# The square roots of a gated recurrence on GpSimd instead of ScalarE

### What is the reference?

```python
# block 1: gated linear recurrence (the change is here)
r = sigmoid(x @ Wa.T + ba);  i = sigmoid(x @ Wx.T + bx)
a = exp(-8 * softplus(-Lam) * r)
u = sqrt(1 - a ** 2) * (i * x)
h[t] = a[t] * h[t-1] + u[t]          # scan over the tokens
x = layernorm(x + h)
# block 2: 8 experts (hidden 128 to 512), top 2 by a router, plus a shared expert
h = x @ down_w + down_b
logits = x @ router_w + router_b - 1e-7 * cost
out = sum_k gate_k * (gelu(gelu(h masked by expert) @ w1 + b1) @ w2 + b2) + 0.1 * shared(h)
x = layernorm(x + out @ up_w + up_b + gelu(x) @ core_w + core_b)
# block 3: linear attention with decay, 16 heads;  block 4: gated feed-forward with a Hadamard transform
x = layernorm(x + decay_attention(x));  x = layernorm(x + fwht(silu(x @ W1.T) * (x @ W3.T)) @ W2.T)
```

### What does the change do?

Both square roots (`root(0)` and `root(1)`) leave ScalarE's program. GpSimd now computes them as `square_a ** 0.5` with a broadcast tile of 0.5; `root(0)` stands behind the scaling of the shared expert's second weights, and `root(1)` behind the first half's reciprocal root. The first transfer of the start block now holds x and all of WA (384 KB in place of 256 KB), the second all of WX (256 KB in place of 384 KB). The output-bias product uses another bank, the logits of the first half use the bank that it had and stand before the first expert product. TensorE gets one dummy of 128 columns more at the start, and three dummies (one of 512 columns, two of 128) ahead of the transposition of the first normalized half (`to_channels(0, x1_tok, ...)`); the two dummies inside the first gate products now stand between the WA and the WX products.

```diff
--- before.py
+++ after.py
@@ -34,7 +34,7 @@
 OUTS = E + 1
 
 ROUTE, R_SHIFT, R_DIFF = 19, 2, 15
-POOL_ONE = 4
+POOL_ONE = 5
 HAD_STEPS = 3
 EPS = 1e-5
 DEN_MIN = 1e-6
@@ -60,7 +60,6 @@
 
 X0 = _cols(CT * P)
 WA = _cols(CT * D)
-WA_MID = WA + CT * P
 WX = _cols(CT * D)
 X1_COLS = _cols(CT * P)
 CST = _cols(CCOLS)
@@ -125,7 +124,7 @@
         c4 = sb("four_softplus", [P, CT])
         ser = sb("softplus_work", [P, 8, CT])
         attn_decay = sb("attn_decay", [P, CT])
-        neg_half, eps = sb("neg_half", [P, 1]), sb("eps", [P, 1])
+        neg_half, half, eps = sb("neg_half", [P, 1]), sb("half", [P, CT]), sb("eps", [P, 1])
 
         bias_uc, bias_r = sb("bias_up_core", [P, D]), sb("bias_router", [P, E])
         sw2_tenth = sb("shared_w2_tenth", [P, L])
@@ -161,7 +160,7 @@
         idle_bank = outs[1]
         qkv_bank = [[turn[0], upto, turn[1]], [outs[1], turn[0], outs[0]]]
         first_bank = [ring[n % 3] if n < MORE else (ring + outs)[(n - MORE) % 5] for n in range(HALVES * NT)]
-        logit_bank = [upto, turn[1]]
+        logit_bank = [turn[1], turn[1]]
         attn_bank = [ring[2], outs[1]]
         ident = cst[:, C_ID:C_ID + P]
 
@@ -188,8 +187,8 @@
             sem = ctx.enter_context(nc.semaphore(name))
             return [Signal(name, 1, sem, h * PER.get(name, 1)) for h in range(HALVES)]
 
-        vec_loaded, x0_wa_loaded, wa_wx_loaded, x1_cst_loaded, bias_loaded = (
-            S(n, 16) for n in ("vec_loaded", "x0_wa_loaded", "wa_wx_loaded", "x1_cst_loaded", "bias_loaded"))
+        vec_loaded, x0_wa_loaded, wx_loaded, x1_cst_loaded, bias_loaded = (
+            S(n, 16) for n in ("vec_loaded", "x0_wa_loaded", "wx_loaded", "x1_cst_loaded", "bias_loaded"))
         dense_loaded, w2a_loaded, w2b_loaded, ew2a_loaded, ew2b_loaded, ew1a_loaded, ew1b_loaded, core_loaded, attn_loaded, w1_loaded, w3_loaded = (
             S(n, 16) for n in ("dense_loaded", "w2a_loaded", "w2b_loaded", "ew2a_loaded", "ew2b_loaded", "ew1a_loaded", "ew1b_loaded", "core_loaded", "attn_loaded", "w1_loaded", "w3_loaded"))
         out_stored = S("out_stored", 16)
@@ -245,8 +244,8 @@
                 sp.dma_start(w[:, lo:hi], weights[:, lo - START_COLS:hi - START_COLS]).then_inc(signal.sem, 16)
 
             sp.dma_start(vec[:], vectors).then_inc(vec_loaded.sem, 16)
-            load_start(X0, WA_MID, x0_wa_loaded)
-            load_start(WA_MID, X1_COLS, wa_wx_loaded)
+            load_start(X0, WX, x0_wa_loaded)
+            load_start(WX, X1_COLS, wx_loaded)
             load_start(X1_COLS, START_COLS, x1_cst_loaded)
             sp.dma_start(bias_part[:], bias_rows).then_inc(bias_loaded.sem, 16)
             load(W2, W2 + FT * D // 2, w2a_loaded)
@@ -273,10 +272,10 @@
                     loaded = x1_cst_loaded if h else x0_wa_loaded
                     pe.wait_ge(loaded.sem, 16)
                 base, signal = ((WA, r_z), (WX, i_z))[g]
+                if h == 0 and g == 1:
+                    keep_warm(2, P)
+                    pe.wait_ge(wx_loaded.sem, 16)
                 for c in range(CT):
-                    if h == 0 and g == 0 and c == 1:
-                        keep_warm(2, P)
-                        pe.wait_ge(wa_wx_loaded.sem, 16)
                     for kt in range(CT):
                         col = base + (c * CT + kt) * P
                         last = pe.matmul(gate_out(h, g, c), w[:, col:col + P], x[h][:, kt, :],
@@ -291,8 +290,7 @@
             def output_bias():
                 pe.wait_ge(bias_loaded.sem, 16)
                 pe.wait_ge(ones_ready.sem, ones_ready.nth())
-                pe.wait_ge(r_tanh[1].sem, r_tanh[1].nth(CT - 1))
-                pe.matmul(turn[1][:, 0:D], ones[:], bias_part[0:2, L:L + D], start=True, stop=True).then_inc(uc_z.sem, 1)
+                pe.matmul(outs[1][:, 0:D], ones[:], bias_part[0:2, L:L + D], start=True, stop=True).then_inc(uc_z.sem, 1)
 
             def hadamard(q):
 
@@ -318,7 +316,7 @@
             def idle(lo, hi):
 
                 if lo == 0:
-                    pe.wait_ge(bias_loaded.sem, 16)
+                    pe.wait_ge(uc_ready.sem, uc_ready.nth())
                     pe.matmul(idle_bank[:, 0:L], cst[0:E + 1, C_ROWS:C_ROWS + P], bias_part[:, 0:L], start=True, stop=False)
                     pe.wait_ge(b1_ready.sem, b1_ready.nth())
                     pe.wait_ge(ew2a_loaded.sem, 16)
@@ -337,7 +335,7 @@
                 if h == 0:
                     pe.wait_ge(x1_cst_loaded.sem, 16)
                 if h:
-                    pe.wait_ge(uc_ready.sem, uc_ready.nth())
+                    pe.wait_ge(route[0].sem, route[0].nth(0))
                 pe.wait_ge(y_ready[h].sem, y_ready[h].nth())
                 for c in range(CT):
                     last = pe.transpose(turn[h][:, c * P:(c + 1) * P], y[:, c, at(h)], ident)
@@ -358,7 +356,7 @@
                 last.then_inc(down_z[h].sem, 1)
 
             def logits(h):
-                freed, i = (h_ready[1], 0) if h else (i_tanh[1], CT - 1)
+                freed, i = (h_ready[1], 0) if h else (r_tanh[1], CT - 1)
                 pe.wait_ge(freed.sem, freed.nth(i))
                 for kt in range(CT):
 
@@ -430,7 +428,7 @@
                 pe.wait_ge(g1_ready[h].sem, g1_ready[h].nth())
                 pe.wait_ge(core_loaded.sem, 16)
 
-                freed, i = (k_ready[0], 0) if h else (route[0], 0)
+                freed, i = (k_ready[0], 0) if h else (i_tanh[1], CT - 1)
                 pe.wait_ge(freed.sem, freed.nth(i))
                 for kt in range(CT):
                     pe.matmul(upto[:, 0:D], g1_t[h][:, kt, :], w[:, CORE + kt * D:CORE + (kt + 1) * D], start=kt == 0, stop=False)
@@ -520,7 +518,7 @@
 
             pe.wait_ge(warm_ready.sem, warm_ready.nth())
             keep_warm(1)
-            keep_warm(4, P)
+            keep_warm(5, P)
             gate_products(0, 0)
             gate_products(0, 1)
             gate_products(1, 0)
@@ -531,12 +529,13 @@
             turn_y(0)
             hadamard(2)
             hadamard(3)
+            keep_warm(1)
+            keep_warm(2, P)
             to_channels(0, x1_tok, x1_ready, x1_turn)
             output_bias()
             down(0)
-            first(0, 0)
             logits(0)
-            for i in range(1, 4):
+            for i in range(4):
                 first(0, i)
             idle(0, 20)
             second(0, 0)
@@ -690,10 +689,6 @@
                 b = g * CT + c
                 act.activation(dst[:, c, at(h)], gate_out(h, g, c), ACT.Tanh, bias=half_b[:, b:b + 1], scale=0.5).then_inc(done[h].sem, 1)
 
-            def root(h):
-                act.wait_ge(a_w[h].sem, a_w[h].nth())
-                act.activation(root_a[:, :, at(h)], sq_a[:, :, at(h)], ACT.Sqrt).then_inc(a_root[h].sem, 1)
-
             def root_table():
                 act.wait_ge(eps_ready.sem, eps_ready.nth())
                 load_table(ACT.Sqrt, eps)
@@ -764,12 +759,10 @@
             tanhs(0)
             gate(0, 1, 0)
             gate(0, 1, 1)
-            root(0)
             gate(1, 0, 0)
             gate(1, 0, 1)
             tanhs(1)
             had_copy(0)
-            root(1)
             load_table(ACT.Gelu)
             had_copy(1)
             gate(1, 1, 0)
@@ -1111,7 +1104,7 @@
 
             def bias_copy():
                 dve.wait_ge(uc_z.sem, uc_z.nth())
-                dve.tensor_copy(bias_uc[:], turn[1][:, 0:D]).then_inc(uc_ready.sem, 1)
+                dve.tensor_copy(bias_uc[:], outs[1][:, 0:D]).then_inc(uc_ready.sem, 1)
 
             def router_bias():
                 dve.wait_ge(x1_cst_loaded.sem, 16)
@@ -1223,6 +1216,10 @@
 
         @block.gpsimd
         def _(pool):
+            def root(h):
+                pool.wait_ge(a_w[h].sem, a_w[h].nth())
+                pool.tensor_tensor(root_a[:, :, at(h)], sq_a[:, :, at(h)], half[:, :].unsqueeze(2).broadcast_to([P, CT, P]), ALU.pow).then_inc(a_root[h].sem, 1)
+
             def rstd(i, h):
                 pool.wait_ge(ln_var[i][h].sem, ln_var[i][h].nth())
                 pool.tensor_tensor(rs[h][:, i, 1:2], rs[h][:, i, 0:1], neg_half[:, :], ALU.pow).then_inc(ln_rstd[i][h].sem, 1)
@@ -1245,6 +1242,7 @@
                 n[0] += 1
 
             link(pool.memset(neg_half[:, :], -0.5))
+            link(pool.memset(half[:, :], 0.5))
             pool.memset(eps[:, :], EPS).then_inc(eps_ready.sem, 1)
             pool.memset(ones[:], 1.0).then_inc(ones_ready.sem, 1)
             pool.memset(b1_spread[:], 0.0).then_inc(spread_zero.sem, 1)
@@ -1254,7 +1252,9 @@
                 link(pool.memset(rest_tok[h][:, E:E + 1], 1.0))
             pool.wait_ge(dense_loaded.sem, 16)
             pool.tensor_scalar(sw2_tenth[:], w[:, SW2:SW2 + L], 0.1, None, ALU.mult).then_inc(sw2_ready.sem, 1)
+            root(0)
             rstd(0, 0)
+            root(1)
             x1_plus_bias(0)
             rstd(0, 1)
             rstd(1, 0)
```

### What does the profiler show before the change?

How to read it: one execution, slowest core, us unless ns; L and a number is a source line. 1 busy time by engine, 2 the same in 40 slices (tenths; PEclk the granted TensorE clock), 3 DMA queues, 4 the chain that set the end, 5 groups by cost and what they waited for, 6 DMA issues and landing times.

```text
span 89.1 us, 1598 instructions; the slowest of 8 cores (85.7 to 89.1 us)
## 1 busy us (share of the span) xinstructions
PE 80.0 (90%) x560; PEld 69.5 (78%) x560; DVE 57.5 (65%) x201; ACT 39.4 (44%) x112; POOL 8.9 (10%) x24
## 2 busy tenths in 40 slices
PE   5987999279999999999999997999999999999920
PEld 3766933258889999978998986799999879899900
DVE  0471587797893584866999848277495877745350
ACT  6213998985216467669970101224304021222710
POOL 6000002230000010002000034011003021000000
PEclk9999999995559999999999999999999999999997
DMA  0989999999999600000000000000000000100001
GB/s 9 219 158 287 285 314 347 327 314 339 320 342 339 261 4 0 0 7 0 0 0 0 0 0 0 7 4 0 0 0 0 7 0 0 59 0 0 0 0 59
DMA packets 2473, 8.93 MB, mean 100 GB/s; under 512 B 409, under 2 KB 674, under 8 KB 2082
## 3 DMA queue, kind: packets, MB, share of 16 engines
q1 hardware_dynamic: 2466, 8.84, 32.1%
HBM read 8.57 MB, written 0.26 MB: 99 GB/s over the span
## 4 chain that ended last, share of the span: by engine, by line
PE 60%; DVE 17%; ACT 10%; DMA 6%; issue 2%; SPq 1%; POOL 1%; DVEq 0%
PE bank L505 16%; PE bank L418 9%; PE bank L517 8%; PE bank L393 7%; DMA weights_sb<-in_start 6%; PE bank L459 3%; ACT L695 3%; PE bank L331 3%; DVE weights_sb L1082 3%; PE bank L492 3%; DVE mixture L960 2%; PE bank L436 2%; PE bank L349 2%; ACT L675 1%; PE bank L467 1%
## 5 line engine op out<-in xcount | busy, mean ns | idle before, releaser
L723 ACT ACTIVATE expert_hidden<-bank,vectors_sb 128x128 f32<-128x128 f32 x42 | 13.1, 373 | 8.7 <-PE bank L393 8.4
L505 PE MATMUL bank<-x_turned,weights_sb 128*128 128x128 f32 x128 | 15.8, 276 | 0.0
L505 PEld LDWEIGHTS bank<-x_turned,weights_sb 128*128 128x128 f32 x128 | 15.5, 192 | 0.5 <-ACT x_turned L671 0.2
L393 PE MATMUL bank<-gelu_h,weights_sb 128*128 128x128 f32 x84 | 13.7, 293 | 0.5 <-ACT gelu_h L714 0.5
L418 PE MATMUL bank<-weights_sb,expert_hidden 128*128 128x128 f32 x80 | 13.3, 287 | 0.5 <-DVE mixture L960 0.5
L393 PEld LDWEIGHTS bank<-gelu_h,weights_sb 128*128 128x128 f32 x84 | 12.2, 206 | 0.8 <-ACT gelu_h L714 0.6
L418 PEld LDWEIGHTS bank<-weights_sb,expert_hidden 128*128 128x128 f32 x80 | 11.3, 198 | 1.3 <-issue 1.1
L751 ACT ACTIVATE expert_hidden<-bank 128x128 f32<-128x128 f32 x16 | 4.2, 275 | 12.8 <-PE bank L505 12.8
L517 PE MATMUL bank<-weights_sb,expert_hidden 128*128 128x256 f32 x32 | 8.4, 383 | 0.0
L1016 DVE SCALAR_TENSOR_TENSOR expert_hidden<-expert_hidden,bank 128x128 f32<-128x128 f32 x16 | 4.5, 282 | 4.8 <-ACT expert_hidden L751 4.7
L1228 POOL TENSOR_TENSOR ln_rstd<-ln_rstd,neg_half 128x1 f32<-128x1 f32 x7 | 3.9, 551 | 35.4 <-DVE ln_rstd L888 35.4
(11 more groups left out here) (152 smaller groups left out, 115.0 us busy)
## 6 DMA issues: line engine op xcount, KB each, us to landing
weights_sb<-in_weights SPq DMA_DIRECT2D x3, 1024.0 KB, 20.1
weights_sb<-in_weights SPq DMA_DIRECT2D x4, 512.0 KB, 9.7
weights_sb<-in_weights SPq DMA_DIRECT2D x2, 768.0 KB, 13.5
weights_sb<-in_start SPq DMA_DIRECT2D x1, 400.0 KB, 6.8
weights_sb<-in_start SPq DMA_DIRECT2D x1, 384.0 KB, 5.2
weights_sb<-in_weights SPq DMA_DIRECT2D x1, 384.0 KB, 14.8
weights_sb<-in_weights SPq DMA_DIRECT2D x1, 264.0 KB, 10.0
weights_sb<-in_start SPq DMA_DIRECT2D x1, 256.0 KB, 3.5
```

Source lines behind the costliest of these rows:

```text
L393: pe.matmul(first_bank[n][:, 0:P], w[:, col:col + P], h_gelu[h][:], start=True, stop=True).then_inc(hid_z[h].sem, 1)
L505: last = pe.matmul(in_ring(h, j)[:, g * P:(g + 1) * P], w[:, col:col + P], x3_t[h][:, kt, :], start=kt == 0, stop=kt == CT - 1)
L723: act.activation(hid[h][:, t, :], first_bank[h * NT + t][:, 0:P], ACT.Gelu, bias=b).then_inc(hid_ready[h].sem, 1)
```

### How fast was the old version?

| | |
|---|---|
| time, median of 2 runs | 90.18 us (89.78 to 90.58) |
| time of the profiled execution | 90.84 us |
| its span on the slowest core | 89.1 us (all cores 85.7 to 89.1) |
| TensorE matmul busy | 80.0 us, 90% |
| VectorE busy | 57.5 us, 65% |
| ScalarE busy | 39.4 us, 44% |
| GpSimd busy | 8.9 us, 10% |
| mean granted TensorE clock, cores 0 to 7 | 0.978, 0.994, 0.955, 1.000, 0.980, 0.980, 0.980, 0.981 |

### What did the forecast say?

The prediction took one chain to bound the kernel, from the first half's root through VectorE to the first expert product. Root 5.5 us later, nothing given back: 90.2 + 5.5 is 95.7 us; predicted 95.6 us, range 93.0 to 101.0.

### Did it help?

New time over old: 1.898, so slower.

The kernel with the change takes 171.68 us (median of 11 runs, 171.44 to 178.28) beside 90.65 us before (median of 10 runs, 89.78 to 91.38). The ratio is 1.898, 95% interval 1.891 to 1.905: 81.0 us slower.

What follows compares the result with a forecast made beforehand.

Steps and rivals of the forecast that it cites:

- the price of the power: GpSimd's power over 256 columns for the first root: 0.8 us as a floor, 2.3 us as likeliest.
- some 10 ns a column: Dear case for GpSimd's power over 256 columns: at that price for each column it would take 3 us.
- The sum: First root ends at 14.56 + 2.3 = 16.9 in place of 11.4 us, 5.5 us later; 90.2 + 5.5 is 95.7 us.
- The place behind the dense transfer: GpSimd's first root waits behind the shared-weight scaling, which needs the dense weights, so it starts at 14.56 us, not 9.79.
- nothing behind the root gives time back: From first root to first expert product: the 5.5 us delay stays, since the product follows at the same distance.
- the 7.9 us from the root to that product: Before the change the root ended at 11.42 us and the first expert product began at 19.33; the distance was to stay.
- The clock: TensorE's low clock, 0.55 over 6 us: dummies and free ScalarE might save at most 2.7 us; longer wait, so nothing counted.
- The strongest way to "not slower": Power at the addition's price (3.9 us later), dummies holding the clock (2.7 us back), normalization not queuing behind ScalarE: 90.9 us.

### Why was the prediction wrong?

The prediction was slower, at 95.6 us and at most 101.0; the time is 171.68 us, beside 90.65 before.

**The main cause.** The power of 0.5 on GpSimd takes 0.159 us a column, which is 41.17 us for the 256 columns of one root; the root on ScalarE took 0.42 us, and 1.28 us for its table. Both powers stand where VectorE waits for them, 44.5 and 35.3 us, and TensorE waits behind VectorE. With the two roots put back on ScalarE and all else of the change kept, the kernel took 89.95 us, ratio 0.990 to before; with a multiplication in place of the power, on the same tiles and in the same place (it leaves the roots out of the result), the instruction took 0.61 us and the kernel 93.93.

**The step that failed: the price of the power, taken as 2.3 us, measured 41.17.** The forecast had two rows: a power of one column at 0.57 us and an addition over 256 columns at 0.72. It took the addition as the floor and "some 10 ns a column" as the dear case. No row supported the 10 ns. The one-column row could not rule out a high price: one row of one column can't split the base of an instruction from its price for each column. The split is some 0.4 us of base and 0.159 us a column, by the powers of 64, 128 and 256 columns at 10.56, 20.75 and 41.17 us. If all of the 0.57 us were the column, 256 of them would be 146 us, and the range should have reached much further up. The Trainium skill, in "GPSIMD Engine Reference", section 3.1, gives about 2.6 cycles an element for a two-operand addition, and 4497 ns for one of 2048 elements, from which 256 elements are an estimated 0.56 us. For the simple operations this case's trace agrees in size, with 0.61 us for the multiplication over 256 columns and 0.73 for the addition; for the power such a price would be far too low, which its 0.159 us a column shows.

**The second root wasn't priced.** The sum counted one root. With 41.17 us in it in place of 2.3, it would have come to 134.5 us (90.2 + 14.56 + 41.17 - 11.42), still 37 us short. With a power of 2.3 us the second would have been hidden: with the cheap multiplication the second one ended at 21.55 us, and VectorE came to its step input only at 26.82. At 41 us it begins at 60.85 and ends at 102.00, and VectorE waits 35.3 us for it, with the routing of the first half behind it in program order and TensorE behind the routing. Some two fifths of the loss are from there: of the 81.0 us in the span, 45.8 are there at the first expert product, 79.3 at the transposition of the second half's sum, so 33.5 come in between.

**The place behind the dense transfer was right.** The forecast was that GpSimd would reach the first root only at 14.56 us, since its queue first waits for the dense weights; it began at 14.82. That this place costs something by itself is shown with the cheap multiplication: ahead of GpSimd's wait for the dense weights the kernel took 89.77 us (ratio 0.981), behind it 93.93 (1.035).

**That nothing behind the root gives time back held up to the first expert product, and the 7.9 us from the root to that product were a little short.** After the change it took 9.1 us, and 8.7 us with the multiplication ahead of the transfer. After the change the normalized half was ready at 61.47 us and its transposition began at 62.97, behind TensorE's Hadamard products, which ran at a clock of 0.51, and the new dummies. With the multiplication ahead of the transfer it was ready at 17.31 and the transposition began at 18.01, behind the dummies; before the change it had followed within 0.1 us.

**The clock was counted as nothing.** With the power TensorE stands idle and is granted half of full speed. That fits the 1.7 us lost behind the second root, where the clock was 0.50 for 2.9 us and 0.85 for 2.4 more. With the roots put back on ScalarE, the clock from 19 to 25 us was 1.00 on all eight cores; before the change, six of the eight had between 0.55 and 0.73. So the clock did come back where the root was early, and the ratio of 0.990 (0.979 to 1.001) leaves open whether it gained time.

**The strongest way to "not slower" did not come about even with a cheap instruction.** The forecast saw that way in a power at the price of an addition, with the dummies holding the clock through the longer wait, and put it at 90.9 us. Its terms add up to 90.2 + 3.9 - 2.7 = 91.4; no row gave the last 0.5. With the multiplication in the same place the instruction was even cheaper than an addition, but the clock from 19 to 25 us was 0.75 on the slowest core, and the kernel took 93.93 us.

### What carries over to other kernels?

Before an operation moves to another engine, find its price for each column and not only for an instruction: two widths of it give the base and the slope, and one narrow row gives neither. If only one narrow row is at hand, take as the upper bound that all of it is paid for each column, and let the range show that. On an engine with one queue, an instruction that others wait for goes ahead of any wait for a late transfer, if its input is there earlier (here that was worth 4.2 us). The cheap stand-in (a multiplication in place of the power) is a good way to measure place and price apart.

### What did the runs show that was not expected?

- GpSimd's power: 0.55, 10.56, 20.75 and 41.17 us for 1, 64, 128 and 256 columns of 128 partitions. A multiplication on the same operands took 0.40 us for 128, 0.51 for 192 and 0.61 for 256. A power for a scalar per token (the reciprocal roots of the normalizations) stays cheap at 0.55 us; a power over a tile doesn't.
- The price doesn't depend on the half, the call or the core: 41.16 to 41.17 us the first time and 41.15 the second, on all eight cores.
- With the roots back on ScalarE, the clock from 19 to 25 us was 1.00 on all eight cores, where six of them had 0.55 to 0.73 before. The new dummies fit that, but they weren't tried by themselves, and other parts of the change were there too.
- With the cheap multiplication ahead of the dense transfer, the chain that ended last passed through TensorE's own program and its dummies, and not through the root.
